# Layer 1's experts: TensorE loops over two slots instead of eight, with row places from a register table and one arrival semaphore

## The chip, the cores and the metric

The program runs on one core of a Trainium2 chip. The metric is the device time of one execution in microseconds (us). The kernel before and the changed kernel compute the same.

## The reference

Two layers work on 8192 tokens (128 graphs of 64 nodes) of 256 values. Each layer is a graph attention with a residual, and then a mixture of 8 experts with a residual; each token goes to its top 2 experts. The change lies in layer 1's mixture:

```python
def _L1_ffn_ref(x, Wg, bg, bias, W1, b1, W2, b2):        # 256 -> 512 -> 256, 8 experts
    gate_logits = x_flat @ Wg + bg + bias
    topk_vals, topk_idx = jax.lax.top_k(gate_logits, 2)
    topk_w = jax.nn.softmax(topk_vals, axis=-1)
    combine = (jax.nn.one_hot(topk_idx, 8) * topk_w[..., None]).sum(axis=1)
    h = jax.nn.relu(jnp.einsum('td,edh->teh', x_flat, W1) + b1)
    y = jnp.einsum('teh,ehd->ted', h, W2) + b2
    return jnp.einsum('ted,te->td', y, combine)
...
x = x + _L0_gnn_ref(_layernorm(x), adj, ...)
x = x + _L0_ffn_ref(_layernorm(x), ...)
x = x + _L1_gnn_ref(_layernorm(x), adj, ...)
x = x + _L1_ffn_ref(_layernorm(x), ...)
```

## The kernel before

**Slots.** The token and expert pairs are sorted by expert and cut into slots of 256 rows (SLOT = 256, ST = 2 tiles of 128 rows). Layer 1 does this in two phases, one for each token's first expert and one for its second. A phase has RUN[1] = 36 slots: 32 hold rows of one expert (BIG[1] = 32), and the last 4 are mixed, with one expert for each half of the slot. That makes 72 slots, 0 to 71; phase 1 begins with slot 36. Layer 0 has one phase of 68 slots with a hidden width of 256.

**One slot on TensorE.** Its loop body for slot s is output(s) (24 matmuls, line 923, the second expert layer), turn_over(s + 3) (8 transposes of the fetched rows, line 892) and hidden(s + 2) (24 matmuls of 256 columns, line 909; 48 of 128 columns where slot s + 2 is mixed). The weights of all experts stay in WREG, and which of them a matmul reads is a register's value. Those values come from the table slot_block: of_slots loads several entries at once (reg_load, line 318) and makes values of them (snap, line 319). In layer 1 the transposes read rows at places that are constants of the code.

**Loops.** all_slots writes a phase as a hardware loop (Fori, line 338) over turns of T slots and then the rest by number, four slots at a time with one table load for each four. For TensorE in layer 1, T is 8 and the loop has 3 turns, so the code holds 8 slots in the loop and 12 by number. The argument (1,) makes phase 1 write its first 8 slots by number too, and its loop then runs 2 turns. Layer 0 loops over 4 slots, 15 turns. ScalarE and VectorE run the same slots through the same function with tables of their own.

**Rows.** GpSimd fetches the rows of a slot into a ring of RING = 8 places in the tile X by indirect DMAs (lines 629 and 638), and scatters them back when VectorE has added the slot's result (line 651). A fetched slot counts on rows_in[s % 8]. The first EARLY = 7 slots of phase 1 are also fetched early, to 7 further places, and count on early_in[0] (four slots) and early_in[1] (three). TensorE waits on those semaphores itself, through loop_wait where the count depends on the loop's register:

```python
def loop_wait(eng, s, value):
    eng.wait_ge(s, value)          # line 241
    eng.wait_ge(go, 1)             # line 242
```

The transposed rows are copied by VectorE (line 1585), ScalarE applies the activation (line 1121), VectorE cuts the hidden values into two fp16 parts (lines 1591 and 1593), copies the output (line 1603) and adds it to the row (line 1616). SyncE issues nothing in this stage; its next instruction is the wait for the last scatters (line 462). GpSimd makes the constants in layer 0's first microseconds (later_constants, line 504).

## Time and profile before

| | us |
|---|---|
| median of 3 runs | 1362.84 (1362.83 to 1363.62) |
| the profiled execution | 1357.16 |
| its span in the trace | 1355.4 |
| layer 1's slots on TensorE, first output to last | 913.52 to 1345.3 |
| one slot of one expert in that stage | 5.69 |

PE is TensorE's matmuls, PEld its weight loads, and PEldq the same engine's sequencer, which issues both: its table loads (TENSOR_LOAD), register operations (FUSED_REGOPS, ALU_OP), semaphore waits (EVENT_SEMAPHORE) and branches don't count as busy time. In a timeline a row gives start, duration, engine, line, operation and tiles, and in square brackets the engine's idle time before it and what ended that; "issue" says that no other engine and no DMA did. Rows of one line and engine give count, then shortest, median and longest duration in ns, then the first and the last start. PEclk is the granted clock as a share of the full one.

### The profile page before, as it was taken

Reading aid. Unit: us, or ns where it says so; the run is one execution under the profiler, and the core shown is the slowest. Engines: PE = TensorE matmul, PEld = TensorE weight load, DVE = VectorE, ACT = ScalarE, POOL = GpSimd, SP = SyncE. Lnnn points to the kernel's source line nnn. Section 1 sums busy time; section 2 is a strip of 40 time slices with the busy share of each in tenths; the row PEclk is TensorE's granted clock in tenths of the full one; section 3 lists DMA queues with packets and bytes.
Section 4 is the critical chain, followed back from the end, with each engine's and each line's share of the span. In section 5 each row is a group of like instructions: output and inputs, shape, how many; then the busy total and the mean of one; then the engine's idle time right before and its main releaser. Section 6 shows DMA issues by size and latency. Waiting matters only on the chain. (4 is left out here: it accounts for less than half of the span.)

```text
span 1355.4 us, 31400 instructions
## 1 busy us (share of the span) xinstructions
PE 1094.2 (81%) x9392; PEld 907.7 (67%) x9393; DVE 961.1 (71%) x1774; ACT 541.4 (40%) x1124; POOL 798.6 (59%) x830
## 2 busy tenths in 40 slices
PE   5979758389999994656777467669999989799996
PEld 4767546148888883445556355359889978688995
DVE  3788778966777774559988687956767756566764
ACT  2655467713222221356767576302222222222221
POOL 3466767027666653878770164046777765777774
PEclk9999865559999997779978756769999999999998
DMA  9311125005555553335643364454555654544441
GB/s 281 70 48 33 50 95 174 0 24 162 164 162 166 165 162 121 88 103 150 176 128 81 84 191 145 62 95 155 181 185 186 188 139 117 159 135 134 141 139 36
DMA packets 121966, 172.00 MB, mean 127 GB/s; under 512 B 35714, under 2 KB 94605, under 8 KB 121616
## 3 DMA queue, kind: packets, MB, share of 16 engines
q0 software_dynamic: 34528, 101.46, 25.8%
q1 hardware_dynamic: 79136, 69.27, 17.1%
q10 hardware_dynamic: 8208, 0.07, 1.0%
q8 instruction: 53, 0.87, 0.3%
q14 instruction: 41, 0.34, 0.1%
HBM read 102.45 MB, written 71.44 MB: 128 GB/s over the span
## 5 line engine op out<-in xcount | busy, mean ns | idle before, releaser
L1121 ACT ACTIVATE arena<-bank,b1T 128x256 f32<-128x256 f32 (+1 forms) x464 | 176.3, 457 | 511.8 <-PE bank L909 511.8
L909 PE MATMUL bank<-arena,WREG 128*128 128x256 f16 (+1 forms) x2784 | 310.9, 266 | 2.3 <-DVE arena L1585 2.3
L923 PE MATMUL bank<-WREG,arena 128*128 x2544 | 300.9, 273 | 13.9 <-issue 9.0
L923 PEld LDWEIGHTS bank<-WREG,arena 128*128 128x128 f16 x2544 | 245.7, 98 | 49.7 <-issue 20.4
L909 PEld LDWEIGHTS bank<-arena,WREG 128*128 x2784 | 252.6, 99 | 31.2 <-issue 3.7
L629 POOL DMA_INDIRECT X<-token_rows,gather_row x144 | 157.4, 1093 | 110.0 <-DVE scatter_row L1579 66.0
L1591 DVE CAST arena<-arena 128x1024 f16<-128x1024 f32 (+1 forms) x140 | 82.0, 586 | 191.8 <-ACT arena L1121 191.8
L619 POOL DMA_INDIRECT arena<-split_tokens,gather_row x136 | 135.2, 994 | 136.9 <-DVE gather_row L1575 63.2
L727 PE MATMUL bank<-wg_sb,arena 128*128 128x258 f32 x512 | 138.6, 417 | 37.0 <-ACT arena L964 31.1
L555 POOL DMA_INDIRECT WREG<-expert_outputs,pos_both x128 | 125.6, 981 | 61.4 <-issue 37.8
L727 PEld LDWEIGHTS bank<-wg_sb,arena 128*128 128x128 f32 x512 | 100.7, 205 | 60.5 <-issue 34.9
L1593 DVE TENSOR_TENSOR arena<-arena 128x1024 f16<-128x1024 f32 (+1 forms) x140 | 135.3, 967 | 4.8
L1585 DVE COPY arena<-bank 128x1024 f16<-128x1024 f16 x140 | 95.4, 682 | 27.8 <-PE bank L892 20.9
L651 POOL DMA_INDIRECT token_rows<-X,scatter_row x72 | 81.4, 1131 | 38.3 <-issue 19.9
L651 POOL DMA_INDIRECT out<-X,scatter_row x72 | 78.9, 1095 | 34.5 <-issue 19.8
L1603 DVE SCALAR_TENSOR_TENSOR arena<-bank,b_bc 128x512 f32<-128x512 f32 (+1 forms) x152 | 96.4, 641 | 3.4 <-PE bank L923 3.4
L755 PE MATMUL bank<-arena 128*128 128x256 f32 x256 | 73.8, 422 | 29.1 <-DVE X L1283 26.6
L812 PE MATMUL bank<-ident,arena 128*128 128x128 f16 x512 | 66.1, 310 | 37.7 <-POOL arena L607 37.1
L607 POOL TENSOR_TENSOR arena<-arena 128x512 f16<-128x512 f32 x64 | 75.3, 1187 | 35.1 <-DVE arena L1379 35.1
L964 ACT ACTIVATE arena<-bank,minus_one,cols 128x258 f32<-128x258 f32 x128 | 70.7, 566 | 52.2 <-PE bank L727 27.9
L1202 DVE BATCH_NORM_STATS2 stats<-X 128x6 f32<-128x256 f32 x256 | 87.5, 411 | 1.5 <-DMA X<-in_x 0.9
L755 PEld LDWEIGHTS bank<-arena 128*128 128x128 f32 x256 | 53.4, 213 | 50.7 <-issue 40.7
(195 smaller groups left out, 1533.7 us busy)
## 6 DMA issues: line engine op xcount, KB each, us to landing
expert_outputs<-arena SPq DMA_DIRECT2D x68, 256.0 KB, 2.8
X<-in_x SPq DMA_DIRECT2D x16, 512.0 KB, 6.0
split_tokens<-arena SPq DMA_DIRECT2D x16, 512.0 KB, 2.9
stage_w<-in_L_ffn_W SPq DMA_DIRECT2D x16, 512.0 KB, 4.5
token_rows<-X SPq DMA_DIRECT2D x8, 1024.0 KB, 7.1
token_rows<-arena SPq DMA_DIRECT2D x16, 512.0 KB, 3.7
stage_w<-in_L_ffn_w SPq DMA_DIRECT2D x16, 256.0 KB, 2.7
X<-token_rows,gather_row POOLq DMA_INDIRECT x158, 3.7
```

The costliest lines, as they stand in the source:

```text
L555: nc.gpsimd.indirect_dma_start(out=ring0[:, o:o + D], out_offset=None, in_=yslots, in_offset=bass.IndirectOffsetOnAxis(ap=pos_i[k][:, t:t ...
L619: nc.gpsimd.indirect_dma_start(out=gat[:, u * 512:(u + 1) * 512], out_offset=None, in_=table, in_offset=bass.IndirectOffsetOnAxis(ap=gathe ...
L629: nc.gpsimd.indirect_dma_start(out=token_row(ST * j + a, 0, ROW), out_offset=None, in_=token_rows[f], in_offset=bass.IndirectOffsetOnAxis( ...
L651: nc.gpsimd.indirect_dma_start(out=to, out_offset=bass.IndirectOffsetOnAxis(ap=scatter_row[:, ST * s + a:ST * s + a + 1], axis=0), in_=tok ...
L727: last = mm(bank[2 + t % 2][:, 0:WA], xT[:, b:b + P], wg(L, c, 0, WA), start=c == 0, stop=c == KC - 1)
L755: last = mm(bank[6 + q % 2][:, a * D:(a + 1) * D], probsT[:, j * P:(j + 1) * P], Wh[g % 2][:, j * WA:j * WA + D], start=True, stop=True)
L909: last = mm(hb, w1_at(L, ea, wh, kc, fc), tT[:, tb:tb + width], start=n == 0, stop=n == 3 * KC - 1)
L923: last = mm(ob[a], hsrc[:, h0:h0 + P], w2_at(L, e[a % len(e)], wh, fc), start=fc == 0 and n == 0, stop=fc == FC - 1 and n == 2)
L1121: ins = A(hid[:, h0:h0 + width], bank[2 + 2 * (u % 2) + fc // 2][:, b0:b0 + width], ACT.Gelu if L == 0 else ACT.Relu, bias=cut(b1T, ea * F ...
L1585: V.tensor_copy(tT[:, (u % 2) * 4 * SLOT:(u % 2 + 1) * 4 * SLOT], bank[u % 2][:].bitcast(F16)).then_inc(T_ev[L], 1)
L1593: tt(hid_lo[:, hb:hb + FC * SLOT], hid[:, hb:hb + FC * SLOT], hid_hi[:, hb:hb + FC * SLOT], ALU.subtract).then_inc(h_split[L], 1)
L1603: ins = stt(o_sb[:, o0:o0 + width].rearrange("p (a d) -> p a d", d=D), bank[6 + u % 2][:, a * width:(a + 1) * width].rearrange("p (a d) -> ...
```

## The change

TensorE's loop over layer 1's slots has turns of 2 slots in both phases: 15 turns a phase, and 6 slots by number, two at a time. Phase 1 has no slots by number ahead of its loop. The rows' places, which differ between ring and early places, now come from a table row_at that GpSimd writes with three more iotas; TensorE loads two entries of it in each turn (places) and addresses the transposes' rows by register. TensorE waits for rows on one semaphore, arrived, which SyncE counts up in the order of the slots after waiting for rows_in or early_in. The early fetches count on two semaphores of layer 0's gather (y_gathered) instead of their own. The other engines' loops stay as they were.

```diff
--- before.py
+++ after.py
@@ -126,6 +126,7 @@
         scatter_row = sb("scatter_row", [P, max(STILES)], U32)
         slot_expert = sb("slot_expert", [1, TOPK * max(KEYS)], I32)
         slot_block = sb("slot_block", [1, TOPK * max(KEYS)], I32)
+        row_at = sb("row_at", [1, SLOTS[1] + 4], I32)
         ex = sb("ex", [P, TOPK * (12 * E + 1)])
         ex_i = sb("ex_i", [P, TOPK * 3 * E], I32)
         soft_cols = sb("soft_cols", [P, 3 * GT])
@@ -211,7 +212,8 @@
         stored = [sem(f"stored_{k}") for k in range(SU)]
         y_gathered = [sem(f"y_gathered_{k}") for k in range(4)]
         rows_in = [sem(f"rows_in_{k}") for k in range(RING)]
-        early_in = [sem(f"early_in_{k}") for k in range((EARLY + 3) // 4)]
+        early_in, early_from = y_gathered[0:(EARLY + 3) // 4], 16 * TOPK * TILES // 4
+        arrived = sem("arrived")
         scattered = [sem(f"scattered_{k}") for k in range(RING)]
         own = sem("dve_own")
 
@@ -323,23 +325,28 @@
 
             return [(n // RUN[L], n % RUN[L]) for n in range(s, min(s + more, SLOTS[L]))]
 
-        def all_slots(eng, L, table, per, ahead, slot, apart=()):
+        def all_slots(eng, L, table, per, ahead, slot, apart=(), turn=None, places=None):
+
+            step = turn or SU
+            T = turn or TURN[L]
+            turns = (BIG[L] - 2) // T
 
             def by_number(f, first, last):
-                for s in range(f * RUN[L] + first, f * RUN[L] + last, SU):
-                    es = of_slots(eng, table, L, phase(s, L, SU + ahead), per)
-                    for u in range(SU):
-                        slot(s + u, s + u, 0, es[u:u + ahead + 1])
+                for s in range(f * RUN[L] + first, f * RUN[L] + last, step):
+                    es = of_slots(eng, table, L, phase(s, L, step + ahead), per)
+                    at_ = places(s) if places else [None] * step
+                    for u in range(step):
+                        slot(s + u, s + u, 0, es[u:u + ahead + 1], at_[u])
 
             for f in range(PHASES[L]):
-                T = TURN[L]
                 begin = 1 if f in apart else 0
                 by_number(f, 0, begin * T)
-                with eng.Fori(begin, TURNS[L]) as i:
+                with eng.Fori(begin, turns) as i:
                     es = of_slots(eng, table, L, [(f, i * T + u) for u in range(T + ahead)], per)
+                    at_ = places(f * RUN[L] + i * T) if places else [None] * T
                     for u in range(T):
-                        slot(f * RUN[L] + i * T + u, f * RUN[L] + u, i, es[u:u + ahead + 1])
-                by_number(f, TURNS[L] * T, RUN[L])
+                        slot(f * RUN[L] + i * T + u, f * RUN[L] + u, i, es[u:u + ahead + 1], at_[u])
+                by_number(f, turns * T, RUN[L])
 
         def rows_of(k):
 
@@ -458,6 +465,13 @@
                         sp.wait_ge(o_ev[L], at(s + 1))
                         sp.dma_start(yslots[s * SLOT:(s + 1) * SLOT, :].rearrange("(a p) d -> p a d", p=P),
                                      o_sb[:, u * ST * D:(u + 1) * ST * D].rearrange("p (a d) -> p a d", a=ST)).then_inc(stored[u], 16)
+            for s in range(SLOTS[1]):
+                early = s - RUN[1]
+                if 0 <= early < EARLY:
+                    sp.wait_ge(early_in[early // 4], early_from + 16 * ST * min(4, EARLY - early // 4 * 4))
+                else:
+                    sp.wait_ge(rows_in[s % RING], 16 * ST * (s // RING + 1))
+                sp.sem_inc(arrived, 1)
             for j in range(RING):
                 sp.wait_ge(scattered[j], 16 * ST * (SLOTS[1] // RING))
 
@@ -504,6 +518,11 @@
                     ins = nc.gpsimd.iota(t_, pattern=pat, base=base, channel_multiplier=cm,
                                          allow_small_or_imprecise_dtypes=True)
                     step(ins)
+                place = 2 * ST * ROW
+                for first, n_, pat, base in ((0, SLOTS[1], [[0, SLOTS[1] // RING], [place, RING]], 0),
+                                             (SLOTS[1], 4, [[place, 4]], 0),
+                                             (RUN[1], EARLY, [[place, EARLY]], RING * place)):
+                    step(nc.gpsimd.iota(row_at[:, first:first + n_], pattern=pat, base=base, channel_multiplier=0))
                 pool.sem_inc(const_ready, 1)
 
             def inverse_root(g):
@@ -693,6 +712,8 @@
             credit(pe, by_pe)
             mm = nc.tensor.matmul
             pe.wait_ge(const_ready, 1)
+            place_regs = []
+
             def column_sums(L):
 
                 pe.wait_ge(gnn_in[L], 48)
@@ -875,18 +896,14 @@
                                   start=g % batches == 0 and b == 0, stop=(g + 1) % batches == 0 and b == BATCH - 1)
                     last.then_inc(inv_mm[L], 1)
 
-                def turn_over(s, u, i):
-
-                    v = u % TURN[L]
+                def turn_over(s, u, i, place):
+
                     if L == 0:
                         loop_wait(pe, gathered[u % SU], i * (16 * ST) + 16 * ST * (u // SU + 1))
                         source = [gat[:, (u % SU * ST + a) * 512:(u % SU * ST + a + 1) * 512] for a in range(ST)]
-                    elif isinstance(s, int) and RUN[1] <= s < RUN[1] + EARLY:
-                        pe.wait_ge(early_in[(s - RUN[1]) // 4], 16 * ST * min(4, EARLY - (s - RUN[1]) // 4 * 4))
-                        source = [token_row(ST * (RING + s - RUN[1]) + a, 0, D).bitcast(F16) for a in range(ST)]
                     else:
-                        loop_wait(pe, rows_in[u % RING], i * (16 * ST) + 16 * ST * (u // RING + 1))
-                        source = [token_row(ST * (u % RING) + a, 0, D).bitcast(F16) for a in range(ST)]
+                        loop_wait(pe, arrived, s + 1)
+                        source = [cut(X[:].bitcast(F16), place + a * (2 * ROW), 2 * D) for a in range(ST)]
                     for j in range(4):
                         for a in range(ST):
                             last = nc.tensor.transpose(bank[u % 2][:, (j * ST + a) * (P // 2):(j * ST + a + 1) * (P // 2)].bitcast(F16),
@@ -924,23 +941,33 @@
                                           stop=fc == FC - 1 and n == 2)
                     last.then_inc(o_mm[L], 1)
 
-                def slot(s, u, i, es):
+                def places(s):
+
+                    if not place_regs:
+                        place_regs.extend(pe.alloc_register(f"place_{k}") for k in range(2))
+                    pe.reg_load(place_regs, cut(row_at, s + 3, 2))
+                    return [pe.snap(r, min_val=0, max_val=(RING + EARLY - 1) * 2 * ST * ROW) for r in place_regs]
+
+                def slot(s, u, i, es, place):
 
                     output(s, u, es[0])
                     if u + 3 < SLOTS[L]:
-                        turn_over(s + 3, u + 3, i)
+                        turn_over(s + 3, u + 3, i, place)
                     if u + 2 < SLOTS[L]:
                         hidden(s + 2, u + 2, es[2])
 
                 pe.wait_ge(split_done[L], at(E if L else 2 * E))
                 pe.wait_ge(slots_ready[L], at(1))
                 first = of_slots(pe, slot_block, L, phase(0, L, 2), 8 * F)
-                turn_over(0, 0, 0)
+                turn_over(0, 0, 0, 0)
                 hidden(0, 0, first[0])
-                turn_over(1, 1, 0)
-                turn_over(2, 2, 0)
+                turn_over(1, 1, 0, 2 * ST * ROW)
+                turn_over(2, 2, 0, 4 * ST * ROW)
                 hidden(1, 1, first[1])
-                all_slots(pe, L, slot_block, 8 * F, 2, slot, (1,))
+                if L == 0:
+                    all_slots(pe, L, slot_block, 8 * F, 2, slot)
+                else:
+                    all_slots(pe, L, slot_block, 8 * F, 2, slot, (), 2, places)
 
 
         @block.scalar
@@ -1122,7 +1149,7 @@
                                     ACT.Gelu if L == 0 else ACT.Relu, bias=cut(b1T, ea * FC + (base + fc), 1), scale=1.0 / WSCALE)
                     ins.then_inc(h_act[L], 1)
 
-                def slot(s, u, i, es):
+                def slot(s, u, i, es, _):
 
                     if u + 2 < SLOTS[L]:
                         activate(s + 2, u + 2, es[2])
@@ -1616,7 +1643,7 @@
                         ins = stt(token_row(k, D, D), o_sb[:, o0:o0 + D], token_row(k, 2 * D + f, 1), token_row(k, D, D), ALU.mult, ALU.add)
                     ins.then_inc(row_done[L], 1)
 
-                def slot(s, u, i, es):
+                def slot(s, u, i, es, _):
 
                     if u + 1 < SLOTS[L]:
                         cut_hidden(s + 1, u + 1)
```

## Rows read from the trace of the kernel before

**Rows 1.** The page, part 1: busy time, share of the span and instructions.

```profile
PE 1094.2 (81%) x9392; PEld 907.7 (67%) x9393; DVE 961.1 (71%) x1774; ACT 541.4 (40%) x1124; POOL 798.6 (59%) x830
```

**Rows 2.** TensorE's waits, 895 to 1345 us: total, times, longest.

```profile
PE bank L892 <- DMA X<-token_rows,gather_row: 20.3, 8, 7.2
PE bank L923 <- issue: 4.7, 6, 1.4
```

**Rows 3.** Two stretches of eight slots: engines' busy time, clock, DMA.

```profile
959.68:1005.73 46.05, 45.67 (x449) 41.06 (x449) 32.29 (x48) 12.44 (x33) 35.21 (x32) 1.00 0.57 181
1005.73:1051.23 45.50, 45.50 (x449) 41.13 (x449) 31.70 (x48) 12.32 (x32) 35.74 (x32) 1.00 0.58 184
```

**Rows 4.** Timeline of TensorE around the loop's first back edge.

```profile
956.40 2.78 PE L909 MATMUL bank<-arena,WREG 128*128 128x256 f16 x24
959.68 2.79 PE L923 MATMUL bank<-WREG,arena 128*128 x24 [0.50 <-issue]
...
962.31 0.61 PE L892 MATMUL bank<-ident,X 128*128 128x128 f16 x8
962.76 2.78 PE L909 MATMUL bank<-arena,WREG 128*128 128x256 f16 x24
```

**Rows 5.** TensorE's sequencer at that back edge: count, ns, first and last start.

```profile
L338 PEldq COMPARE_BRANCH  x1: 218/218/218, 957.4 to 957.4; - x1
...
L318 PEldq TENSOR_LOAD <-slot_block x1: 1112/1112/1112, 957.8 to 957.8; - x1
...
L319 PEldq FUSED_REGOPS  x1: 180/180/180, 959.0 to 959.0; - x1
```

**Rows 6.** Its register operations for one slot's hidden and one slot's output matmuls.

```profile
L909 PEldq FUSED_REGOPS  x16: 42/46/46, 943.7 to 945.8; - x16
...
L923 PEldq FUSED_REGOPS  x8: 46/46/46, 963.8 to 964.7; - x8
```

**Rows 7.** Its table loads: two entries at 896 us, six in layer 0.

```profile
L318 PEldq TENSOR_LOAD <-slot_block x1: 547/547/547, 896.1 to 896.1; - x1
...
L318 PEldq TENSOR_LOAD <-slot_block x12: 816/818/834, 320.4 to 460.8; - x12
```

**Rows 8.** An output's matmuls begun when the sequencer goes on to the transposes.

```profile
L923 PE MATMUL bank<-WREG,arena x7: 272/273/273, 947.6 to 948.3; 128*128 x7
...
L242 PEldq EVENT_SEMAPHORE  x1: 51/51/51, 948.3 to 948.3; - x1
```

**Rows 9.** Timeline of TensorE from the end of phase 0 to the end.

```profile
1085.35 2.78 PE L923 MATMUL bank<-WREG,arena 128*128 x24
...
1099.28 2.79 PE L923 MATMUL bank<-WREG,arena 128*128 x24 [1.37 <-issue]
...
1112.54 1.03 PE L892 MATMUL bank<-ident,X 128*128 128x128 f16 x8 [3.84 <-DMA X<-token_rows,gather_row]
...
1117.07 2.79 PE L923 MATMUL bank<-WREG,arena 128*128 x24
...
1180.16 0.96 PE L892 MATMUL bank<-ident,X 128*128 128x128 f16 x8 [2.61 <-DMA X<-token_rows,gather_row]
...
1184.90 2.78 PE L923 MATMUL bank<-WREG,arena 128*128 x24
...
1205.58 0.62 PE L892 MATMUL bank<-ident,X 128*128 128x128 f16 x8 [0.83 <-DMA X<-token_rows,gather_row]
...
1324.85 2.79 PE L923 MATMUL bank<-WREG,arena 128*128 x24 [0.92 <-issue]
```

**Rows 10.** Timeline of GpSimd at the start of phase 1.

```profile
1147.56 1.02 POOL L651 DMA_INDIRECT out<-X,scatter_row  x1 [2.07 <-DVE X L1616]
```

**Rows 11.** Timeline of GpSimd around its last constants.

```profile
33.63 0.15 POOL L504 IOTA rank<- 128x8 f16 x1
43.44 1.06 POOL L545 TENSOR_TENSOR b_bc<-stacked_id,arena 128x512 f32<-128x512 f32 x1 [9.66 <-ACT arena L964]
```

**Rows 12.** SyncE's waits, 860 to 1356 us: total, times, longest.

```profile
SPq L462 <- DMA out<-X,scatter_row: 494.1, 4, 477.1
```

## The prediction

> **What bounds the kernel now.** The page's first part says that TensorE is the busiest engine [rows 1], but a mean over stages says nothing of layer 1's slots, so I read TensorE's own waits in that stage next. From 895 to 1345 us it waits 20.3 us for fetched rows and 4.7 us for its own issue, and for hardly anything else [rows 2]. In the timeline a slot is output, transposes, hidden, with no gap: 959.68 to 962.31 to 962.76, and eight slots without a back edge take 45.50 us [rows 3, 4], 5.69 us a slot, 11.38 for two. So TensorE's instruction stream is the path here, and the other engines have room. Eight slots with the loop's back edge take 46.05 us [rows 3]: a back edge costs 0.55 us, and the 0.50 us of idle time beside it is put down to "issue" [rows 4]. This is the number to explain, because the change goes from few back edges to thirty turns.
>
> **Why a back edge costs 0.55 us.** The sequencer runs ahead of the matmuls and a queue limits its lead. At 948.3 us it goes on to the transposes, having issued all 24 output matmuls, and 7 of them have begun [rows 8]: with the one that runs, some 18 are ahead, 18 x 0.109 (2.62 us over 24) = 1.96 us. At the end of a turn it branches (taken in 0.22 us at 957.4), loads ten table entries in 1.11 us and makes values of them in 0.18 us [rows 5]. With the small instructions between, and the waits ahead of the output, TensorE gets its next matmul at 959.68 [rows 4], 2.35 us after the sequencer left the last hidden matmul at 957.3. The lead there was some 1.8 us, since hidden began at 956.40 and would have ended near 959.1. 2.35 - 1.8 = 0.55.
>
> A page of the Trainium skill, Advanced Engine Details and Errata, section Sequencer and Instruction Queues, gives TensorE's queue 64 entries. With a weight load and a matmul as an entry each that would be 32 matmuls ahead, 3.5 us, and these back edges would cost nothing; the trace has 18 and a cost, so the sum goes by 18. By 64 the changed turn would be 0.4 us longer and not 1.15, and the whole some 16 us slower.
>
> **The change part by part.** First the sequencer's work for a slot. Each register address costs it a register operation: 16 for hidden, 943.7 to 945.8, and 8 for an output, 963.8 to 964.7 [rows 6], about 0.125 us apiece, and the matmuls between them cost nothing beside. With its waits, hidden takes it 2.2 us (TensorE 2.62), an output 1.3 us (TensorE 2.62), and the transposes, now with constant addresses, about 0.2 us (TensorE 0.45, [rows 4]).
>
> *Rows by register.* Eight transposes have eight different addresses (two tiles, four blocks), so I add eight register operations: 8 x 0.125 + 0.2 = 1.2 us of sequencer for 0.45 us of TensorE. They lie under queued matmuls, but take 0.75 us off the lead that the turn's end needs.
>
> *Table loads.* A turn has one load of 4 entries and one of 2, each with a register operation. Loads of 2, 6 and 10 entries took 0.55, 0.82 and 1.11 us [rows 5, 7]. I take 0.75 for 4 and the nearest row, 0.55, for 2. The bounds are 0.55 for each (the row of 2) and 1.11 for each (this stage's row). Control before was 1.9 us with its load of 1.11. After it: 0.8 + 0.75 + 0.55 + 0.25 for the second load's surroundings = 2.35 us, and 0.45 for the waits ahead of the output: 2.8. Bounds: 2.45 and 3.7.
>
> *One turn of two slots.* The lead is full, 1.96 us, when the second output has been issued, since an output takes 1.3 us to issue and 2.62 to run. The transposes take it to 1.2, hidden brings 0.44 back: 1.65. TensorE then idles 2.8 - 1.65 = 1.15 us at each back edge. A turn takes 11.38 + 1.15 = 12.53 us. Bounds by the loads: 12.2 and 13.4.
>
> *Phase 0.* Fifteen turns: 188.0 us. Before, the same 30 slots took 913.52 to 1085.35 = 171.8 us, its own back edges included [rows 9]: +16.1. The next two slots are followed by mixed hiddens with two experts each, 32 register operations (4.1 us) against 3.2 us of matmuls. With control of 1.85 (no branch) they take 14.5 us, against 13.93 before (1085.35 to 1099.28, [rows 9]): +0.6.
>
> *The phase boundary.* At 1112.54 TensorE has idled 3.84 us for the early rows of slot 36 [rows 9]. That chain hangs on slot 32's output (VectorE, a scatter, the fetch), so its distance from that output stays, and what is slower in between is hidden. From the transposes to output 34 took 4.53 us before [rows 9]. After it is 1.1 (transposes issued from an empty queue) + 4.1 + 1.85 + 0.25 = 7.3: +2.8. Sum: 19.5.
>
> *Start of phase 1.* Here GpSimd sets the pace: it fetches again the slots fetched early. Its first scatter still waits for VectorE, 2.07 us [rows 10], three slots into the phase. Those are 3 x 0.6 = 1.8 slower, of which 0.7 goes into a wait of TensorE for rows: +1.1. From there to slot 46's rows at 1180.16 the rows come late whatever TensorE does, and its 20.3 us of waits are mostly these and the boundary's [rows 2, 9]. So slower slots cost nothing there. If that cover were gone, five turns of 1.15 would come on top, 6 us. From those transposes to output 44 took 4.74 us [rows 9]; now 1.1 + 2.2 + 2.8 = 6.1: +1.35. Sum: 22.0.
>
> *The rest of phase 1.* Slots 44 to 67 took 1184.90 to 1324.85 = 139.95 us [rows 9], with one back edge and one wait of 0.83 us that slower slots swallow. Now 11 turns x 12.53 + 14.5 = 152.3: +12.35. The last four slots are mixed; with 16 + 8 + 32 register operations a slot the hidden of the last one is issued some 0.8 us later, and two more groups' loads come before it ends in VectorE's chain: +1.2. Sum: 35.5.
>
> *Costed at nothing.* SyncE waits for the last scatters through the whole stage, 477 us at a stretch [rows 12], so its counting delays nobody else; counting adds a hop to each row's arrival, hidden by slots fetched seven ahead, and perhaps 0.2 us at each wait at the boundary. The bound is 0 to 2 us in all. The three iotas come at 33.8 us, where GpSimd then idles 9.66 us, and one takes 0.15 [rows 11]: without that cover they cost under 1 us. Less code (16 slots of it for 48) removes nothing from the path, since stretches by number run without gaps, as eight slots in 45.50 us show. ScalarE and VectorE keep their loops.
>
> **The rivals.**
> *Forecast, 0.72:* the sequencer becomes the bound, +35.5 us. With the loads at their low bound 26 turns save 0.35 each: +24. With half the way to the high bound: +50.
> *The cheap turn, 0.12:* the transposes' addresses cost nothing (their operations are merged, or the lead is deeper than 18 matmuls). Then the lead at the back edge stays 1.96 and a turn loses 0.8 at most, or 0.4 with a deeper lead: 26 turns, less the three back edges gone, give +10 to +20, about 1378 us. Against it: every hidden matmul with a new address has its own operation now [rows 6].
> *The clock falls, 0.06:* a gap of 1.15 us every 12.5 us lets the granted clock drop. The clock was 1.00 with a gap of 0.50 in the stretch [rows 3]; behind the 2.61 us of idle time at 1180.16 the transposes took 0.96 us for 0.61 [rows 9]. If half the turns paid that on the transposes and one hidden of 2.78 us, 1.5 to 1.7 us each, 20 us more: about 1418.
> *No change, 0.04:* the rows' arrival and not TensorE sets the end, through GpSimd. It would need GpSimd's four indirect DMAs a slot to take 5.69 us or more everywhere; but phase 0 has no wait for rows in 170 us [rows 2, 9]. About 1363.
> *Faster, 0.06:* the waits for rows in phase 1 shrink. They are 9.3 us behind the boundary (20.3 less 7.2 at the stage's start and 3.84 at it, [rows 2, 9]). If arrival in order through SyncE, which frees TensorE from waiting on groups of four and three slots, let them begin sooner, up to 9 us would go: 1354. It decides only where a turn's loss is under 0.35 us (26 turns x 0.35 = 9), a third of my estimate. Against it: the diff still waits for the groups.
>
> **How the numbers follow.** The profiled execution took 1357.16 us, its span 1355.4, and the median of the runs is 5.7 us above it. The sum is made in the trace: 1357.2 + 35.5 = 1392.7 for a profiled execution, and 1362.84 + 35.5 = 1398 for the median. The forecast alone reaches from +24 to +50, 1387 to 1413. To hold eight in ten I go down to the cheap turn, 1377, and up to 1415. Faster by over 0.2% (which is about what a measurement of this kernel can tell): 0.06; within it: 0.04; slower: 0.90.
>
> **What would show it.** The stretch of eight loop slots takes 50 us instead of 46; TensorE's waits for "issue" in the stage grow from 4.7 to about 30 us in some 30 times, at line 923, each about 1.1 us; line 892 has eight register operations a slot; 32 more loads or so, of row_at, of 0.5 to 0.7 us; waits for rows shrink. The prediction is wrong if the transposes carry no register operations, if a load is slower than 1.1 us, or if PEclk falls in phase 0's loop.

## The result, and the profile after

The changed kernel takes 1393.72 us (median of 9 runs, 1389.51 to 1398.05) where the kernel before takes 1359.82 (10 runs, 1355.63 to 1363.62): 33.9 us slower, a ratio of 1.0246 [1.0223, 1.0269] (some 30 to 37 us). The forecast was 35.5 us slower. The profiled execution took 1394.88 us, its span 1393.1, 37.7 us more than before; 34.3 of these lie between TensorE's first and last output of layer 1's slots. The other 3.4 lie ahead of that stage: in the profiles of this study, e8 left aside, its first output starts anywhere from 913.5 to 921.6 us, in kernels whose layer 0 is the same on TensorE, so nothing is read into them.

The stage was cut where the prediction cut it, at output starts read from the timeline (the first column names the slots; "T36" is where slot 36's transposes start):

| stretch | before | after | difference | predicted |
|---|---|---|---|---|
| 0 to 30, phase 0's loop | 171.83 | 185.34 | +13.5 | +16.1 |
| 30 to 32 | 13.93 | 14.69 | +0.8 | +0.6 |
| 32 to T36 | 13.26 | 13.09 | -0.2 | 0 |
| T36 to 34 | 4.53 | 7.29 | +2.8 | +2.8 |
| 34 to 44, start of phase 1 | 67.83 | 72.75 | +4.9 | +2.45 |
| 44 to 68 | 139.95 | 151.36 | +11.4 | +12.35 |
| 68 to the end | 20.47 | 21.63 | +1.2 | +1.2 |
| the stage | 431.8 | 466.1 | +34.3 | +35.5 |

The page's first part, to be laid beside [rows 1]:

```profile
PE 1107.4 (79%) x9392; PEld 909.5 (65%) x9393; DVE 964.0 (69%) x1774; ACT 541.4 (39%) x1124; POOL 803.6 (58%) x833
```

TensorE runs the same 9392 matmuls, and GpSimd 3 instructions more, the iotas. TensorE's waits from 895 to 1390 us, total, times, longest, against [rows 2]:

```profile
PE bank L940 <- issue: 34.8, 36, 2.1
PE bank L909 <- SPq L474: 11.7, 4, 7.4
```

The wait for its own issue went from 4.7 us to 34.8, all of it ahead of an output. The wait for rows, now released by SyncE's count, shrank from 20.3 to 11.7. Eight loop slots, four turns, in the view by windows, against the first of [rows 3]:

```profile
954.37:1003.64 49.27, 46.18 (x448) 40.80 (x449) 32.19 (x48) 12.54 (x33) 37.01 (x33) 1.00 0.54 171
```

49.27 us instead of 46.05, at a granted clock of 1.00. The timeline of three turns shows where the time goes:

```profile
954.37 2.79 PE L940 MATMUL bank<-WREG,arena 128*128 x24 [1.11 <-issue]
...
966.35 2.79 PE L940 MATMUL bank<-WREG,arena 128*128 x24 [0.43 <-issue]
...
978.99 2.79 PE L940 MATMUL bank<-WREG,arena 128*128 x24 [1.10 <-issue]
```

Two kinds of back edge take turns: from 954.37 to 966.35 are 11.98 us and from there to 978.99 are 12.64, so one costs 0.60 over the 11.38 of two slots and the next 1.26. The sequencer's rows at two following back edges and in the transposes between them say why:

```profile
L344 PEldq COMPARE_BRANCH  x1: 208/208/208, 951.7 to 951.7; - x1
...
L320 PEldq TENSOR_LOAD <-slot_block x1: 999/999/999, 952.0 to 952.0; - x1
...
L948 PEldq TENSOR_LOAD <-row_at x1: 532/532/532, 953.3 to 953.3; - x1
...
L909 PEldq FUSED_REGOPS  x8: 42/46/46, 955.5 to 956.4; - x8
...
L320 PEldq TENSOR_LOAD <-slot_block x1: 337/337/337, 964.7 to 964.7; - x1
```

The load of four slot entries took 1.00 us in one turn and 0.34 in the next, and their difference, 0.66 us, is that of the two kinds of back edge; I had taken 0.75 for every turn. The eight register operations at the transposes are there, 0.124 us apart. The load of row_at has one price in phase 0:

```profile
L948 PEldq TENSOR_LOAD <-row_at x14: 529/532/534, 928.6 to 1088.5; - x14
```

At the phase boundary and in phase 1 the timeline reads as follows; against [rows 9]:

```profile
1116.93 2.79 PE L940 MATMUL bank<-WREG,arena 128*128 x24 [1.60 <-issue]
...
1130.02 1.17 PE L909 MATMUL bank<-ident,X 128*128 128x128 f16 x8 [2.61 <-SPq L474]
...
1137.31 2.79 PE L940 MATMUL bank<-WREG,arena 128*128 x24 [1.77 <-issue]
...
1163.77 4.46 PE L940 MATMUL bank<-WREG,arena 128*128 x24 [2.00 <-issue]
...
1188.40 1.13 PE L909 MATMUL bank<-ident,X 128*128 128x128 f16 x8 [1.47 <-SPq L474]
...
1194.53 4.44 PE L940 MATMUL bank<-WREG,arena 128*128 x24 [2.12 <-issue]
```

The wait for slot 36's rows fell from 3.84 to 2.61 us, so that the slower slots in front of it cost nothing, as forecast. Two outputs took 4.46 and 4.44 us for 2.79. The window over the first of them has a granted clock (the third number from the end) of 0.60, so it ran in part at the lower of the two levels, 1.2 GHz:

```profile
1163.77:1168.07 4.30, 4.30 (x25) 3.21 (x25) 1.81 (x2) 0.00 (x0) 2.35 (x2) 0.60 0.65 177
```

TensorE had idled 2.00 us just before, and 2.12 before the other. A third such output, that of slot 68 at 1361.42, followed 1.56 us of idle time. In the loop of phase 0, whose gaps are 0.4 to 1.2 us, none did. The kernel before has such a stretch too: behind its 2.61 us of idle time at 1180.16 the granted clock is 0.64 up to output 44, and the hidden there took 4.14 us for 2.78:

```profile
1180.92 4.14 PE L909 MATMUL bank<-arena,WREG 128*128 128x256 f16 x24
```

### The profile page after: what moved, and what is told of

It is laid out like the page before. It is cut to its first block and busy times, and to the rows that moved or that the text cites. A ratio compares the mean times of both kernels' runs of the same rounds, so it can differ in the third digit from the quotient of the medians.

```text
span 1393.1 us, 32350 instructions
## 1 busy us (share of the span) xinstructions
PE 1107.4 (79%) x9392; PEld 909.5 (65%) x9393; DVE 964.0 (69%) x1774; ACT 541.4 (39%) x1124; POOL 803.6 (58%) x833
## 5 line engine op out<-in xcount | busy, mean ns | idle before, releaser
L940 PE MATMUL bank<-WREG,arena 128*128 x2544 | 306.1, 276 | 42.4 <-issue 39.2
L648 POOL DMA_INDIRECT X<-token_rows,gather_row x144 | 167.3, 1162 | 111.1 <-DVE scatter_row L1606 67.5
L748 PE MATMUL bank<-wg_sb,arena 128*128 128x258 f32 x512 | 139.7, 420 | 42.7 <-ACT arena L991 34.3
L1630 DVE SCALAR_TENSOR_TENSOR arena<-bank,b_bc 128x512 f32<-128x512 f32 (+1 forms) x152 | 96.6, 642 | 16.1 <-PE bank L940 15.4
L670 POOL DMA_INDIRECT token_rows<-X,scatter_row x72 | 76.7, 1065 | 51.8 <-DVE X L1643 33.1
L626 POOL TENSOR_TENSOR arena<-arena 128x512 f16<-128x512 f32 x64 | 75.3, 1187 | 35.5 <-DVE arena L1406 35.5
```

What stands on the lines that cost most here:

```text
L648: nc.gpsimd.indirect_dma_start(out=token_row(ST * j + a, 0, ROW), out_offset=None, in_=token_rows[f], in_offset=bass.IndirectOffsetOnAxis( ...
L670: nc.gpsimd.indirect_dma_start(out=to, out_offset=bass.IndirectOffsetOnAxis(ap=scatter_row[:, ST * s + a:ST * s + a + 1], axis=0), in_=tok ...
L748: last = mm(bank[2 + t % 2][:, 0:WA], xT[:, b:b + P], wg(L, c, 0, WA), start=c == 0, stop=c == KC - 1)
L940: last = mm(ob[a], hsrc[:, h0:h0 + P], w2_at(L, e[a % len(e)], wh, fc), start=fc == 0 and n == 0, stop=fc == FC - 1 and n == 2)
L1630: ins = stt(o_sb[:, o0:o0 + width].rearrange("p (a d) -> p a d", d=D), bank[6 + u % 2][:, a * width:(a + 1) * width].rearrange("p (a d) -> ...
```

## The experiments

The theory: TensorE's sequencer is the path. A turn's end costs what the control work there (branch, table loads, register values) exceeds the lead that the queue allows. The rivals: the addresses of the transposes cost nothing (the cheap turn); the clock; the new path of the arrival count. Each run is compared with the kernel before on the same chip, whose medians were 1359.3 us for e1 to e4, 1357.8 for e5 to e8 and 1357.0 for e9 to e11. The last column is the difference of the medians, and the interval of the ratio says how sure it is, 1.6 to 4 us either way.

| run | us | ratio | over before |
|---|---|---|---|
| e1_turns_of_8 | 1395.01 | 1.0253 [1.0223, 1.0284] | +35.8 |
| e2_arrived_alone | 1360.48 | 1.0011 [0.9999, 1.0022] | +1.2 |
| e3_constant_source | 1368.56 | 1.0074 [1.0056, 1.0093] | +9.3 |
| e4_load_twice | 1392.37 | 1.0247 [1.0228, 1.0266] | +33.1 |
| e5_one_row_by_register | 1379.93 | 1.0159 [1.0132, 1.0187] | +22.1 |
| e6_second_live_load | 1420.55 | 1.0460 [1.0442, 1.0478] | +62.7 |
| e7_loads_ahead | 1407.92 | 1.0363 [1.0344, 1.0381] | +50.1 |
| e8_before_loads_ahead | 1350.01 | 0.9948 [0.9927, 0.9968] | -7.8 |
| e9_aligned_fours | 1379.33 | 1.0156 [1.0139, 1.0173] | +22.3 |
| e10_turns_of_8_aligned | 1378.33 | 1.0161 [1.0144, 1.0178] | +21.3 |
| e11_loads_spread | 1368.58 | 1.0083 [1.0065, 1.0102] | +11.6 |

### The parts of the change, one at a time

**e2_arrived_alone.** The kernel before, with only the counting by SyncE.

```diff
...
-                        loop_wait(pe, rows_in[u % RING], i * (16 * ST) + 16 * ST * (u // RING + 1))
+                        loop_wait(pe, arrived, s + 1)
```

> The kernel before with the arrival semaphore alone: SyncE counts, TensorE waits on it, rows at constant places, turns of 8. Theory A: 0 to 2 us slower than before. Theory B: most of the 34 us. Theory C: 0.

1.2 us slower, with 1.0 just inside the interval. TensorE's waits in the stage are close to those of before (20.3 us for rows, 4.7 for issue), with a new releaser for the rows:

```profile
PE bank L900 <- SPq L468: 17.1, 7, 7.3
...
PE bank L931 <- issue: 5.6, 8, 1.4
```

The semaphore carries none of the loss, and brings no gain either: the rival that rows would come sooner falls.

**e1_turns_of_8.** The changed kernel with turns of eight slots (four by number), so 2 back edges in phase 0 and not 14.

```diff
...
-                    pe.reg_load(place_regs, cut(row_at, s + 3, 2))
+                    pe.reg_load(place_regs[:n], cut(row_at, s + 3, n))
...
-                    all_slots(pe, L, slot_block, 8 * F, 2, slot, (), 2, places)
+                    all_slots(pe, L, slot_block, 8 * F, 2, slot, (), 8, places)
```

> The changed kernel with its register table and its arrival semaphore, but with turns of 8 slots (and 4 by number), so 6 turns in place of 30. Theory A (the sequencer's lead is used up at each turn's control work): each of the 4 back edges costs 1.7 to 2.3 us in place of 0.55, and the groups by number, free before, lose about 0.9 us each; 10 to 14 us slower than the kernel before, 20 us faster than the changed one. Theory B (the wait for rows through SyncE costs the time, slot by slot): all 72 slots still pay it, 25 us or more slower than before. Theory C (a back edge costs its 0.55 us whatever stands in it): within 2 us of before.

A miss: as slow as the change itself. The load of eight row entries, and TensorE's idle time at that back edge:

```profile
L948 PEldq TENSOR_LOAD <-row_at x1: 2187/2187/2187, 970.4 to 970.4; - x1
```

```profile
973.20 2.79 PE L940 MATMUL bank<-WREG,arena 128*128 x24 [3.22 <-issue]
```

The ten entries of the kernel before took 1.11 us and six in layer 0 took 0.82 [rows 5, 7], but eight entries took 2.19 here. Few turn ends with 3 us of idle time cost what many with 1 us do. Part of it is the clock: five of this run's outputs took 4.29 to 5.30 us for 2.79, at a granted clock of 0.50 to 0.63, 9.9 us in all where the changed kernel's three lost 5.0. A load's price doesn't follow the number of its entries; this became a question of its own (e9, e10).

**e3_constant_source.** All transposes of layer 1 read a constant tile, so its experts work on other values than the rows.

```diff
-                                                       source[a][:, j * P:(j + 1) * P], ident16[:])
+                                                       source[a][:, j * P:(j + 1) * P] if L == 0 else minus16[:], ident16[:])
```

> The changed kernel, but layer 1's transposes read a constant tile instead of the fetched rows, so they need no register operation; the experts' outputs of layer 1 are then not those of the rows. The loads of the row table stay. Theory A: the lead at a turn's end is some 0.35 us larger, 26 turns, and the slots after a wait or with two experts save about 1 us each: 10 to 14 us faster than the changed kernel, 20 to 24 slower than before. Theory C (turns only): no faster than the changed kernel.

A miss: only 9.3 us slower than before. The reason is in the sequencer's rows: the stage has loads of slot_block and none of row_at, because with no reader for the values the built program leaves out their load. So this run is "turns of two with one table load": 30 slots in 174.38 us, 0.25 a turn over 11.38. Two things were taken away where one was meant, and it can't say which of them is worth what.

**e5_one_row_by_register.** The last of the eight transposes keeps its register address, seven read the constant tile, and the load lives.

```diff
-                                                       source[a][:, j * P:(j + 1) * P], ident16[:])
+                                                       source[a][:, j * P:(j + 1) * P] if L == 0 or (j, a) == (3, 1) else minus16[:], ident16[:])
```

> The changed kernel, but of layer 1's eight transposes of a slot only the last reads the fetched rows by register; the other seven read a constant tile, so layer 1's expert outputs are not those of the rows. The row table's load is live, with one register operation a slot in place of eight. The earlier kernel without any such operation was 9 us slower than before, and the compiler had dropped its unused loads. Theory A (lead minus control work): the load and its surroundings, 0.75 us, come back, seven register operations (0.87 us a slot) don't: 0.95 and 0.3 us of idle time at alternate turns, 19 to 23 us slower than before. Theory D (the register operations alone made the difference, the load is hidden): 9 to 12 us slower.

As expected: +22.1. This splits the loss of phase 0's 15 turns into parts, each a difference of two output-to-output times over 15:

| | 30 slots | a turn over 11.38 | added |
|---|---|---|---|
| e3: turns of two, one load | 174.38 | 0.25 | 0.25 |
| e5: and the row load, one address | 180.98 | 0.69 | 0.44 |
| after: and seven more addresses | 185.34 | 0.98 | 0.29 |

Seven addresses are 0.87 us of sequencer and cost 0.29, since they lie under queued matmuls and only what the lead lacks at the turn's end counts. The prediction has this as a lead of 1.65 us instead of the full 1.96: 0.31. The cheap turn falls with it. The row load is 0.53 us and adds 0.44: in e3 every second turn had no idle time, so there the lead still covered part of it. In the whole stage e5 is 14.1 us shorter than the changed kernel, and only 4.4 of these lie in phase 0's loop.

**e4_load_twice.** A second, identical load into the same registers.

> The changed kernel with the two-entry load of the row table done twice in each turn: 0.53 us for the load and 0.06 around it, some 33 times. Theory A: each comes on top of the idle time at the turn's end, 16 to 19 us slower than the changed kernel, 50 us slower than before. Theory B: hidden, no slower than the changed kernel.

Nothing about loads can be read from it: the trace has one load of row_at a turn, so the second had been dropped as the unused loads of e3 had. What ran is the changed kernel, and it repeats its time: 1.0247 and 1.0246. Waits for issue: 35.6 us, 36 times.

**e6_second_live_load.** The second load goes to registers of its own, and tile 1's transposes use them.

```diff
...
+                    for k in (0, 2):
+                        pe.reg_load(place_regs[k:k + 2], cut(row_at, s + 3, 2))
...
+                    return [(now[0], now[2]), (now[1], now[3])]
```

> The changed kernel with a second load of the same two entries of the row table, into registers of their own that the second tile's transposes use, so that it can't be dropped; the register operations of the transposes stay eight. Theory A: 0.53 + 0.06 + 0.1 = 0.7 us more at each of some 33 turns and groups, most of it on the path: 16 to 22 us slower than the changed kernel, 50 to 56 slower than before. Theory D: no slower than the changed kernel.

The direction is right and the expected size was too small: 29 us over the change and not 16 to 22. Now the load is there twice a turn:

```profile
L950 PEldq TENSOR_LOAD <-row_at x26: 528/534/535, 939.9 to 1096.3; - x26
```

In phase 0 a turn is 13.03 us long (195.39 over 15), 0.67 more than in the changed kernel, and that is the expected 0.7: a load at the turn's end, once the lead is used up, is paid in full. The stage is 26.1 us longer than the changed kernel's, 10.0 of them in phase 0's loop; from slot 44 to 68 it is 9.6 longer, where 11 such turns would be 7.4, and the boundary and the start of phase 1 add 6.4 (15.57 to 13.09, 8.00 to 7.29, 75.05 to 72.75, and 0.9 from 30 to 32). Not all of that is the load's own time. Six outputs took 4.23 to 4.46 us at a granted clock of 0.60 to 0.64, where the changed kernel has three: 9.6 us lost for 5.0. One of them is output 32, on which slot 36's rows hang; the time from it to their transposes is 15.6 us in e9 and e10 too, where it also took 4.46 us. So the lower clock, 4.6 us of it, is a good part of what the expectation lacked.

### Where the loads stand

**e7_loads_ahead.** In the changed kernel both loads for the next turn are issued in the turn's last slot, between output and transposes, where the queue is full and the sequencer would wait anyway.

```diff
...
                     output(s, u, es[0])
+                    if after_output:
+                        after_output()
                     if u + 3 < SLOTS[L]:
```

> The changed kernel with the same loads, but issued for the next turn in the last slot of the one before, between its output and its transposes, where the queue is full. Theory A: the loads lie where the sequencer would wait for the queue, but a turn's whole sequencer work, 11.5 to 12.1 us, is still over TensorE's 11.38, so not all is won: 8 to 14 us faster than the changed kernel, 20 to 26 slower than before. If the lead were no limit and only the place of the load counted: as fast as before.

A miss of sign: 16 us slower than the change, where 8 to 14 faster was expected. TensorE now idles ahead of the transposes:

```profile
947.43 2.78 PE L968 MATMUL bank<-WREG,arena 128*128 x24
950.96 1.13 PE L937 MATMUL bank<-ident,X 128*128 128x128 f16 x8 [0.75 <-issue]
```

and the loads themselves, of six entries since the next group can be mixed, are long:

```profile
L322 PEldq TENSOR_LOAD <-slot_block x2: 830/1277/1724, 961.6 to 974.3; - x2
...
L977 PEldq TENSOR_LOAD <-row_at x2: 531/667/803, 962.6 to 976.2; - x2
```

In one turn they are 1.79 and 0.53 us (from 948.2), in the next 0.83 and 0.80 (from 961.6), in the third 1.72 and 0.53. With their values 1.79 + 0.53 us exceed a lead of 1.96, so it is used up in one piece; 0.83 + 0.80 nearly does. Either way the transposes then come from an empty queue, 1.11 to 1.13 us for 0.61. Two turns take 26.03 us (950.96 to 976.99) against 24.6. I had overlooked that a turn of two slots has no spare sequencer time: what was moved out of one gap opened another. The longer loads are the other part, and how much each part takes was not separated.

**e8_before_loads_ahead.** The same move in the kernel before, in both layers, where a turn has four or eight slots and one load.

> The kernel before (constant places, turns of 8 and 4) with TensorE's table loads for the next turn or group issued in the last slot of the one before, between its output and its transposes, in both layers. Theory A: 14 back edges of layer 0 at 0.49 us, 3 of layer 1 at 0.55, and the groups of mixed slots at 1.37 and 0.92 us lose their idle time: 8 to 11 us faster than before. Theory C (a back edge costs what the branch costs, wherever the load stands): no change but the 2.3 us of the mixed groups.

7.8 us faster than before (some 4 to 10 by the interval), just under the 8 to 11 expected, and the only kernel of the study that beats it. In layer 0 (308 to 516 us) the waits for issue fall from 4.3 us in 13 times to this:

```profile
PE bank L960 <- issue: 0.6, 2, 0.4
```

and its slots from 215.1 us to 208.4. In layer 1 the stage gives 1.3 us: the loop gains 1.2, and of what the other stretches gain, the wait for rows at the boundary takes 1.2 back. The two together are 8.0 us; the profiled execution as a whole is only 2.2 us shorter, since the stretches ahead of the two layers' slots came out 5.7 us longer in it, and a single profile can't say whether they always do.

### What a table load costs

**e9_aligned_fours.** The changed kernel, with both tables laid out in groups of four entries, one group for each turn, so that each load begins at a multiple of 16 bytes.

```diff
...
-                    pe.reg_load(place_regs, cut(row_at, s + 3, 2))
+                    pe.reg_load(place_regs, cut(row_at, 2 * s, 4))
```

> The changed kernel (turns of 2) with both tables written out in groups of four entries, one group for each turn, so that each load in the loop starts at a multiple of 16 bytes. In the changed kernel the load of four slot entries took 0.34 us in one turn and 1.00 in the next, and the load of two row entries 0.53. Theory A with the price of a load set by its alignment: both loads 0.34 us in each turn, control work 1.85 us in place of 2.05 and 2.71, idle time 0.4 us a turn in place of 0.60 and 1.27; 12 to 15 us faster than the changed kernel, 19 to 22 slower than before. If the alternation has another cause: as the changed kernel.

At the edge of what was expected: +22.3, 12 us less than the change, with the same number of turns, branches and addresses and with more entries loaded. In phase 0 every load of four has one price now, and the waits for issue shrank from 34.8. The first of the two views reads slot_block's copy, which lies in the tile stats:

```profile
L323 PEldq TENSOR_LOAD <-stats x14: 332/335/337, 926.7 to 1079.4; - x14
...
L959 PEldq TENSOR_LOAD <-row_at x14: 332/333/335, 927.3 to 1080.0; - x14
```

```profile
PE bank L951 <- issue: 19.7, 36, 1.4
```

The alternation is gone: 13 of phase 0's 15 turns cost 0.36 to 0.38 us over 11.38 (0.4 expected). That loop took 177.19 us, 0.54 a turn less than in the changed kernel, and the two loads together are 0.53 us shorter on average. No output of it ran at the lower clock in either kernel, so this difference is put down to the loads.

**e10_turns_of_8_aligned.** e1 with the row table shifted by one entry, which puts the loads of eight at a multiple of 16 bytes.

```diff
...
-                    pe.reg_load(place_regs[:n], cut(row_at, s + 3, n))
+                    pe.reg_load(place_regs[:n], cut(row_at, s + 4, n))
```

> The kernel with turns of 8 and rows by register, with its row table moved by one entry, so that the loads of eight and of four row entries start at a multiple of 16 bytes. They took 1.95 to 2.4 us and 1.02 us. Theory A with the price set by alignment: about 0.55 and 0.34 us, 1.4 us less idle time at each of 5 turns and 0.7 in the groups by number: 10 to 12 us faster than without the shift, 22 to 25 slower than before. Otherwise: no difference.

Close to what was expected: +21.3, so one entry's shift takes 14 us off e1 (10 to 12 expected). In the profiles the stage is 17.2 us shorter, of which 6.5 are e1's additional time in outputs at the lower clock; the rest is of the size of the loads. The load of eight, 1.95 and 2.19 us in e1's loop:

```profile
L948 PEldq TENSOR_LOAD <-row_at x2: 591/592/593, 962.4 to 1009.5; - x2
```

**e11_loads_spread.** e10 with the loads inside the turn, one behind the output of slot 3 and one behind that of slot 5 (slots 1 and 2 in groups by number).

> The same with turns of 8, rows by register and the shifted row table, and both table loads for the next turn issued inside the turn, apart from each other: the slot entries after the output of slot 3, the row entries after the output of slot 5 (1 and 2 in the groups by number). A full lead of 1.96 us covers each load (1.25 and 0.7 us with what is around them), and the slots after it fill the lead again. Theory A: no idle time at the back edges; left are the eight register operations in the mixed slots and after waits, 2 to 8 us slower than before. Theory D (register rows cost their time slot by slot): 15 us or more slower than before.

A small miss: +11.6 where 2 to 8 was expected. The first 30 slots are as fast as before, 171.86 us for 171.83, with the rows addressed by register. So in turns of eight the addresses and the row load are hidden. The slot table's load of ten is not quite: 0.36 to 0.41 us remain behind it in each turn, 1.2 in the loop, which is what the two back edges of the kernel before cost. The stage is 7.4 us longer: 2.3 at the boundary (32 to T36 1.1, T36 to 34 1.2), 1.8 from 34 to 44, 2.6 from 44 to 68, 0.8 behind. Where TensorE waits for rows, the sequencer stands at the wait with an empty queue, and the addresses are paid then:

```profile
1164.96 1.19 PE L948 MATMUL bank<-ident,X 128*128 128x128 f16 x8 [1.37 <-SPq L513]
```

One hidden of 2.78 us takes 4.46 in that stretch, at 1181.59, as one of the kernel before took 4.14 at 1180.92, so this adds little. The other 4 us of its 11.6 lie outside the stage or in the spread between profile and runs, and were not placed.

## Why the prediction was right

**What bounds it.** The reading held: the sequencer's lead sets the price of a turn's end. The sequencer's rows of the changed kernel as it goes on from an output to the wait ahead of the transposes:

```profile
L940 PE MATMUL bank<-WREG,arena x6: 272/272/273, 960.1 to 960.6; 128*128 x6
...
L243 PEldq ALU_OP  x1: 32/32/32, 960.7 to 960.7; - x1
```

6 of the 24 matmuls have begun at 960.7 us, so 18 are ahead, or 19 by the way the prediction counted (7 begun, and the one that runs counted in): its lead of 18, give or take one. The Trainium skill's 64 entries (Advanced Engine Details and Errata, section Sequencer and Instruction Queues) would have made it 16 us slower by the prediction's estimate. No trace here shows that lead, and the measured 33.9 speaks for 18.

**Rows by register** was forecast to take 0.31 us off a turn's lead; e5 gives 0.29.

**Table loads** is the term that was off. 0.75 for four entries stands for 1.00 and 0.34 in turn, a mean of 0.67, and 0.55 for two was 0.53. Together they are 0.10 us a turn too much. A turn came to 12.36 us instead of 12.53, 2.6 us over phase 0's 15 turns and about 1 from slot 44 to 68; the other 0.07 of the 0.17 was not placed. I had ordered loads by their number of entries and the rows that I had taken from the trace of before held nothing against that; its ten and six entries were both aligned. The lower bound was wrong by its own terms: 0.55 for each load makes the control 2.6 us and not 2.45, a turn 12.33 and not 12.2, and 0.35 for 26 turns is 9 us and not the 11.5 that the +24 needs. By the terms the forecast's range began near +29 (0.2 us less for some 33 turns and groups), and the measured difference lies in that too.

**30 to 32, 32 to T36 and T36 to 34** hold within 0.2 us: mixed hiddens by their register operations, and the wait for rows that swallows slower slots.

**Start of phase 1** measured +4.9 for +2.45, and its two terms missed in opposite ways. Up to slot 46's transposes (1204.81) it was +4.4 for +1.1. GpSimd's first scatter of that phase came 34.05 us behind output 34, where it had come 30.49 behind it before; GpSimd had waited 4.93 us for VectorE ahead of it (at 1171.36), where it had waited 2.07 [rows 10]. From there to slot 46's rows it was 33.45 us for 32.60, so the rows do set the pace there, as forecast. What was too small is the term ahead of the scatter, three slots of 0.6 less 0.7: outputs 34 to 39 took 4.5 us more than before. Two turn ends lie in it (0.97 and 2.00 us of idle time), and output 38 behind the second took 4.46 us, 1.67 more than at the full clock. From slot 46's transposes to output 44 it was +0.5 for +1.35: the 4.74 us of before had 1.67 us of lower clock in them, which the prediction had seen at these transposes and left in its base, and the changed kernel has none there.

So the mechanism of the clock rival, which had 0.06, did act, in 3 outputs of 72 behind 1.56 us of idle time and more, and not in the turns of phase 0 as that rival had it; and it acts in the kernel before too. The tail came out at +1.2 with such an output inside, so what I had summed there must have been smaller. The errors of both signs (3.6 too much for the turns, 2.5 too little here) partly cancel, and 34.3 for 35.5 is in part luck.

**Costed at nothing** held: SyncE's counting cost 1.2 us in e2, with an interval from 0 to 3. The three iotas were not run by themselves. The code is smaller, and the page's third part has 36 packets of instruction loads where it had 53, with no gain on the path.

**The signs in the trace.** 49.27 us for eight slots (50 forecast), 34.8 us of issue waits in 36 times (30 in 30), eight operations at the transposes, row loads of 0.53, less waiting for rows: as written. One sign of being wrong did show, a load slower than 1.1 us: four loads of slot_block took 1.15 to 1.48 us, two with six entries ahead of the mixed slots and two in phase 1's loop. They are 4 of 36 and together 0.9 us above that mark, so they decide nothing.

## What to carry to other kernels

Before a hardware loop is made shorter, count its control work in the sequencer's rows (branch, loads, register values, addresses) and compare it with the lead that the queue allows at that place: what exceeds it is paid in every turn, and less code gives nothing back when the stretches by number had no gaps. Put table loads where the queue is full and the turn is long enough to win the lead back (e8: 7.8 us for the kernel before; e7: 16 us lost with turns of two), and lay a table out so that each load of four entries or more begins at a multiple of 16 bytes (e9 and e10: 12 and 14 us). When one part is taken away, look in the trace whether something else went with it, as the loads did in e3 and e4.

## What the runs showed of the hardware

- **Table loads.** Two entries of 4 bytes took 0.53 to 0.55 us. Four took 0.33 to 0.34 at a multiple of 16 bytes and 1.00 between two of them; eight took 0.59 at a multiple and 1.95 to 2.4 at an odd entry; ten, aligned, 1.07 to 1.18 in the kernel before. As if a load went in fours from its first entry, each four in one access where it is aligned and else one entry at a time. That alignment matters was put to the test in e9 and e10; the reading by fours is a guess that fits these rows. It doesn't fit all: two entries took 0.76 and 0.78 us twice in the changed kernel and 0.79 to 0.88 in every second turn of e7's phase 0, and some aligned loads of phase 1 took longer than the same loads in phase 0 (0.38 to 0.59 us for four in e9, 1.27 to 1.32 for ten in e8). What lengthens those was not tested.
- **Register addresses.** Each new one costs the sequencer 0.124 us, and eight transposes still take 0.61 us while 18 matmuls are queued; from an empty queue they took 1.1 to 1.2 us.
- **The clock.** In the changed kernel outputs ran in part at the lower level behind idle times of 2.00, 2.12 and 1.56 us, and none did behind the gaps of 0.4 to 1.2 in phase 0. Gaps of 1.60 and 1.77, at 1116.93 and 1137.31, were passed at 2.79 us an output, and so was one of 3.22 us in e1, while an output of e9 fell behind 1.40. So the length of the gap alone doesn't decide; what does was not tested.
